# Two output tiles begun by their first halves, with a third PSUM bank

### What does this kernel compute?

```python
zxbcdt = hidden_states @ in_proj_w.T
...
y = y * jax.nn.silu(gate)
yg = y.reshape(b, l, G, GROUP_SIZE)
var = jnp.mean(yg * yg, axis=-1, keepdims=True)
y = (yg * jax.lax.rsqrt(var + EPS)).reshape(b, l, DIN) * norm_w
return y @ out_proj_w.T
```

### Which lines change?

A list `TILE_HALVES` gives the order of the sixteen halves: (0, 0), (1, 0), (0, 1), (1, 1), and from tile 2 on as before. Tile i gathers in bank i % 3, the third being the second bank of `ps_y`. `y_high` and `y_low` of pieces 0 and 1 move ahead of the taps of B and C, and pieces of a first half wait only for pairs 0 to 3. The row sums stand before the fourth half, the root step behind piece 4, and the first two tiles are added behind piece 5. ScalarE waits, ahead of the decays that write `ps_y`, until six tiles are added.

```diff
@@ -167,6 +167,11 @@
+        TILE_HALVES = [(0, 0), (1, 0), (0, 1), (1, 1)] + [(i, half) for i in range(2, 8) for half in range(2)]
+
+        def out_ps(i):
+            return (ps_a[:, 0, :], ps_a[:, 1, :], ps_y[:, 1, :])[i % 3]
+
         def slot_no(g, p):
             return g * (PPG + 1) + p + 2
 
@@ -527,6 +532,7 @@
                             first_tap(x_next, fa, half, cp)
 
                         act.wait_ge(res_added, START + q + 1)
+                        act.wait_ge(tile_added, START + g * 8 - 2)
                         decays(0)
                         tap(0)
                         act.wait_ge(m_ready, q * 2 + 1)
@@ -551,15 +557,17 @@
 
                 def y_high(j):
 
-                    i, half = divmod(j, 2)
-                    act.wait_ge(y_gated, START + g * PPG + PPG)
+                    i, half = TILE_HALVES[j]
+                    act.wait_ge(y_gated, START + g * PPG + (half + 1) * 4)
 
                     act.wait_ge(y_used, START + g * HH + max(j - 1, 0))
                     act.wait_ge(y_lo_ready, START + g * HH + max(j - 1, 0))
                     src = ys[:, half * 4 * SEQ:(half + 1) * 4 * SEQ].rearrange("p (c t) -> p c t", c=4)[:, :, i * P:(i + 1) * P]
-                    eng.activation(y_hi[half][:, :, :], src, ACT.Copy).then_inc(y_hi_ready, 1)
-
-
+                    eng.activation(y_hi[j % 2][:, :, :], src, ACT.Copy).then_inc(y_hi_ready, 1)
+
+
+                y_high(0)
+                y_high(1)
                 act.wait_ge(yoff_done, START + g * PPG + PPG)
                 act.wait_ge(cpar_in[0], (g * 5 + 7) * 16)
                 act.wait_ge(proj[1], slot_no(g, PPG) * 2 + 1)
@@ -569,8 +577,6 @@
                 act.wait_ge(cpar_in[1], (g * 5 + 6) * 16)
                 act.wait_ge(proj[0], slot_no(g, PPG) * 2 + 1)
                 first_tap(b_T, ft, 0, cpar[1])
-                y_high(0)
-                y_high(1)
                 act.wait_ge(proj[0], slot_no(g, PPG) * 2 + 2)
                 first_tap(b_T, ft, 1, cpar[1])
                 act.wait_ge(proj[1], slot_no(g, PPG) * 2 + 2)
@@ -582,7 +588,7 @@
                 silu(c_T, conv_no(g, PPG) + 1)
                 for j in range(2, HH):
                     y_high(j)
-                    if j == 3:
+                    if j == 4:
                         act.wait_ge(rs_step, g * 6 + 2)
                         eng.activation(rs[:, 2, :], rs[:, 1, :], ACT.Sqrt).then_inc(rs_root, 1)
 
@@ -794,37 +800,35 @@
                         dve.wait_ge(y_lo_ready, START + g * HH)
                         eng.scalar_tensor_tensor(out=ys[:, bass.ds(p * SEQ, SEQ)], in0=x_now[:, :], scalar=v[:, DCOL:DCOL + 1], in1=fy,
                                                  op0=ALU.mult, op1=ALU.add).then_inc(res_added, 1)
-                taps_of(c_T, fn, 0, cpar[0], conv_no(g, PPG))
-                taps_of(b_T, ft, 0, cpar[1], conv_no(g, PPG), 1)
-
                 def y_low(j):
 
-                    i, half = divmod(j, 2)
-                    dve.wait_ge(y_gated, START + g * PPG + PPG)
+                    i, half = TILE_HALVES[j]
+                    dve.wait_ge(y_gated, START + g * PPG + (half + 1) * 4)
                     dve.wait_ge(y_hi_ready, START + g * HH + j + 1)
                     dve.wait_ge(y_used, START + g * HH + max(j - 1, 0))
                     src = ys[:, half * 4 * SEQ:(half + 1) * 4 * SEQ].rearrange("p (c t) -> p c t", c=4)[:, :, i * P:(i + 1) * P]
-                    eng.tensor_tensor(y_lo[half][:, :, :], src, y_hi[half][:, :, :].bitcast(F32), ALU.subtract).then_inc(y_lo_ready, 1)
+                    eng.tensor_tensor(y_lo[j % 2][:, :, :], src, y_hi[j % 2][:, :, :].bitcast(F32), ALU.subtract).then_inc(y_lo_ready, 1)
 
                 y_low(0)
+                y_low(1)
+                taps_of(c_T, fn, 0, cpar[0], conv_no(g, PPG))
+                taps_of(b_T, ft, 0, cpar[1], conv_no(g, PPG), 1)
+
                 taps_of(b_T, ft, 1, cpar[1], conv_no(g, PPG), 2)
-                y_low(1)
                 taps_of(c_T, fn, 1, cpar[0], conv_no(g, PPG), 3)
                 for j in range(2, HH):
-                    i, half = divmod(j, 2)
                     y_low(j)
-                    if j == 3:
+                    if j == 4:
 
                         dve.wait_ge(sq_done, g + 1)
                         newton(ps_y[:, 0, 0:8], EPS, 1.0 / GROUP_CH, rs_step, rs_root, g * 6, g + 1)
 
                         eng.memset(sqs[:, :], 0.0).then_inc(sqs_clear, 1)
 
-                    if j >= 3 and half == 1:
-                        for t in ([6, 7] if j == HH - 1 else [i - 1]):
-                            dve.wait_ge(y_used, START + g * HH + 2 * t + 2)
-                            eng.scalar_tensor_tensor(out=acc[:, t, :], in0=ps_a[:, t % 2, :], scalar=rs[:, 4, t:t + 1],
-                                                     in1=acc[:, t, :], op0=ALU.mult, op1=ALU.add).then_inc(tile_added, 1)
+                    for t in {5: (0, 1), 7: (2,), 9: (3,), 11: (4,), 13: (5,), 15: (6, 7)}.get(j, ()):
+                        dve.wait_ge(y_used, START + g * HH + TILE_HALVES.index((t, 1)) + 1)
+                        eng.scalar_tensor_tensor(out=acc[:, t, :], in0=out_ps(t), scalar=rs[:, 4, t:t + 1],
+                                                 in1=acc[:, t, :], op0=ALU.mult, op1=ALU.add).then_inc(tile_added, 1)
                     if j == 2 * TURN_AT + 1:
                         keep_b(g + 1)
                     if j == 2 * TURN_AT + 3:
@@ -1006,32 +1010,30 @@
                 project(ps_n, 1, slot_no(g, PPG), (1,))
 
                 pe.wait_ge(taps, conv_no(g, PPG) * 6)
-                pe.wait_ge(wo_lo_ready, START + g * PPG + PPG)
-                for i in range(8):
-                    if i == 1:
+                for j, (i, half) in enumerate(TILE_HALVES):
+                    if j == 3:
 
                         pe.wait_ge(sq_added, START + g * PPG + PPG)
                         pe.wait_ge(res_added, START + g * PPG + PPG + 1)
                         for t in range(8):
                             ins = eng.matmul(ps_y[:, 0, t:t + 1], sqs[:, t * P:(t + 1) * P], ones[:, 0:1], start=True, stop=True)
                         ins.then_inc(sq_done, 1)
-                    if i >= 2:
-                        pe.wait_ge(tile_added, START + g * 8 + i - 1)
-
-                    if i == TURN_AT:
+                    if half == 0 and i >= 3:
+                        pe.wait_ge(tile_added, START + g * 8 + i - 2)
+
+                    if (i, half) == (TURN_AT, 0):
                         pe.wait_ge(conv_done, conv_no(g, PPG) + 2)
                         turn_b(g + 1)
-                    if i == TURN_AT + 1:
+                    if (i, half) == (TURN_AT + 1, 0):
                         scores_bc(g + 1)
-                    n = 0
-                    for half in range(2):
-                        pe.wait_ge(y_lo_ready, START + g * HH + 2 * i + half + 1)
-                        for k in range(4):
-                            ws = slice((half * 4 + k) * HID, (half * 4 + k + 1) * HID)
-                            for a, w in ((y_hi, wo_hi), (y_hi, wo_lo), (y_lo, wo_hi)):
-                                ins = eng.matmul(ps_a[:, i % 2, :], a[half][:, k, :], w[:, ws], start=(n == 0), stop=(n == 23))
-                                n += 1
-                        ins.then_inc(y_used, 1)
+                    pe.wait_ge(wo_lo_ready, START + g * PPG + (half + 1) * 4)
+                    pe.wait_ge(y_lo_ready, START + g * HH + j + 1)
+                    for k in range(4):
+                        ws = slice((half * 4 + k) * HID, (half * 4 + k + 1) * HID)
+                        for n, (a, w) in enumerate(((y_hi, wo_hi), (y_hi, wo_lo), (y_lo, wo_hi))):
+                            ins = eng.matmul(out_ps(i), a[j % 2][:, k, :], w[:, ws],
+                                             start=(half == 0 and k == 0 and n == 0), stop=(half == 1 and k == 3 and n == 2))
+                    ins.then_inc(y_used, 1)
```

### What does the profiler show before the change?

How to read it: one execution, slowest core, us unless ns; L and a number is a source line. 1 busy time by engine, 2 the same in 40 slices (tenths; PEclk the granted TensorE clock), 3 DMA queues, 4 the chain that set the end, 5 groups by cost and what they waited for, 6 DMA issues and landing times.

```text
span 1670.7 us, 33688 instructions
## 1 busy us (share of the span) xinstructions
PE 1628.3 (97%) x9948; PEld 1381.6 (83%) x9948; DVE 1250.4 (75%) x2256; ACT 1012.5 (61%) x1987; POOL 810.0 (48%) x512
## 2 busy tenths in 40 slices
PE   5699999999999999999999999999999999999999
PEld 4488888888888888888888888888888888888887
DVE  4878884888758885688847887488865888578873
ACT  4467763677437773577626775377734776367751
POOL 3736760466405762166603765056730767136650
PEclk9799999999999999999999999999999999999999
DMA  6154422243303432143212443033420443123411
GB/s 187 41 150 109 119 58 47 78 123 99 83 13 102 118 93 59 32 123 100 81 47 68 122 110 83 0 108 100 115 60 22 122 110 83 47 62 104 128 43 50
DMA packets 96894, 142.04 MB, mean 85 GB/s; under 512 B 36209, under 2 KB 36337, under 8 KB 96753
## 3 DMA queue, kind: packets, MB, share of 16 engines
q1 hardware_dynamic: 96160, 141.26, 31.4%
q10 hardware_dynamic: 720, 0.62, 0.1%
HBM read 136.50 MB, written 5.34 MB: 85 GB/s over the span
## 4 chain that ended last, share of the span: by engine, by line
PE 93%; DVE 4%; DMA 1%; ACT 1%; issue 1%; SPq 0%; DVEq 0%; ACTq 0%
PE ps L848 45%; PE ps L1032 21%; PE ps L999 7%; PE ps L988 6%; PE ps L975 6%; PE ps L963 4%; DVE y_lo L807 1%; PE ps L867 1%; PE ps L1016 1%; DVE b_T L621 1%; PE ps L899 0%; DMA acc<-x_dram 0%; PE ps L858 0%; DMA pair_vectors<-ys 0%; ACT b_T L414 0%
## 5 line engine op out<-in xcount | busy, mean ns | idle before, releaser
L310 POOL TENSOR_TENSOR w_lo<-w_raw,w_hi 128x512 fp32r<-128x512 f32 x150 | 195.4, 1306 | 687.9 <-ACT w_hi L410 669.2
L848 PE MATMUL ps<-xn_hi,w_hi 128*128 128x512 f32 x1184 | 481.4, 407 | 0.0
L848 PE MATMUL ps<-xn_hi,w_lo 128*128 128x512 f32 x1184 | 463.3, 391 | 0.0
L848 PE MATMUL ps<-xn_lo,w_hi 128*128 128x512 f32 x1184 | 462.0, 390 | 0.0
L520 ACT ACTIVATE ps<-rows,vec 128x128 f32<-128x128 f32 x1024 | 308.9, 353 | 76.4 <-DVE ys L795 45.2
L848 PEld LDWEIGHTS ps<-xn_hi,w_lo 128*128 128x128 f32 x1184 | 222.6, 188 | 49.2
L848 PEld LDWEIGHTS ps<-xn_hi,w_hi 128*128 128x128 f32 x1184 | 223.5, 189 | 40.9 <-issue 1.4
L848 PEld LDWEIGHTS ps<-xn_lo,w_hi 128*128 128x128 f32 x1184 | 223.7, 189 | 40.0
L807 DVE TENSOR_TENSOR y_lo<-ys,y_hi 128x512 fp32r<-128x512 f32 x128 | 105.5, 829 | 166.9 <-ACT y_hi L560 166.9
L560 ACT ACTIVATE y_hi<-ys 128x512 fp32r<-128x512 f32 x128 | 78.9, 629 | 220.3 <-PE ps L1032 219.6
L1032 PE MATMUL ps<-wo_hi,y_hi 128*128 128x512 f32 x512 | 203.2, 397 | 5.3 <-DVE y_lo L807 5.3
(11 more groups left out here) (136 smaller groups left out, 2424.0 us busy)
## 6 DMA issues: line engine op xcount, KB each, us to landing
w_raw<-w_in_dram SPq DMA_DIRECT2D x148, 256.0 KB, 3.3
yoff<-exp_cumsum SPq DMA_DIRECT2D x128, 224.0 KB, 3.6
rows<-cumsum_rows SPq DMA_DIRECT2D x64, 256.0 KB, 3.7
wo_raw<-w_out_dram SPq DMA_DIRECT2D x64, 256.0 KB, 2.7
rows<-cumsum_rows SPq DMA_DIRECT2D x64, 192.0 KB, 3.9
rows<-cumsum_rows SPq DMA_DIRECT2D x64, 128.0 KB, 3.9
rows<-cumsum_rows SPq DMA_DIRECT2D x64, 64.0 KB, 4.1
pair_vectors<-ys SPq DMA_DIRECT2D x1, 2112.0 KB, 6.5
```

The costliest lines, as they stand in the source:

```text
L310: eng.tensor_tensor(w_lo[slot][:, :], w_raw[slot][:, :], w_hi[slot][:, :].bitcast(F32), ALU.subtract).then_inc(lo_ready[slot], 1)
L848: ins = eng.matmul(dst[:, h, :], w[slot][:, kt * P:(kt + 1) * P], a[:, kt, h * HALF:(h + 1) * HALF], start=(kt == 0 and n == 0), stop=(kt ...
```

### How fast was the old version?

| what | value |
|---|---|
| median of three runs | 1671.98 us |
| the profiled execution | 1672.45 us, its span 1670.7 us |
| TensorE matmul busy | 1628.3 us (97%) |
| VectorE, ScalarE, GpSimd busy | 1250.4, 1012.5, 810.0 us |
| mean granted TensorE clock | 0.995 |
| output-tile matmuls on the chain that ended last | 21% of the span |

### Did it help?

The kernel needs nearly the same time, 0.33% less.

The changed kernel takes 1666.12 us (median of 7 runs, 1665.94 to 1667.10), against 1672.06 us (7 runs, 1671.05 to 1673.25) for the kernel before. The ratio is 0.9967 with a 95% interval of 0.9956 to 0.9978: 0.33% faster, 5.9 us. The profiled execution spans 1664.6 us (before 1670.7), with the same mean clock of 0.995 and the same number of matmuls, 9948.

What follows compares the result with a forecast made beforehand. TensorE was taken to bound the kernel; 1.06 us a group regained less 0.35 lost at the third piece gave 0.7, 5.6 us in all: 1671.98 - 5.6 = 1666.4 us, range 1664.2 to 1669.8.

Steps and rivals of the forecast that it cites:

- the group's end lost 1.06 us: From last projection matmul to row sums: 6.75 us pass where 5.69 are needed; 1.06 us a group, 8.5 in all, goes.
- only eight times at the tiles: TensorE's waits at the output tiles: once a group for the first low part of y, 5.3 us in all.
- the late low part had two reasons: First low part of y: VectorE reaches it after two sets of taps, then takes 2.90 us, not 0.69, while GpSimd works.
- the third piece is wanted sooner: Second half of tile 0: TensorE comes at about 249.64, its low part at 249.85; a 0.2 us wait returns.
- the last taps at 245.2: VectorE's last taps in a group: start when ScalarE's first tap ends, at 245.2 instead of 247.70.
- The slower restart: TensorE after its wait at the second half of tile 0: some 0.1 us lost a group besides the wait.
- The sum, 0.7 us a group: Net gain over the group: 1.06 - 0.35 = 0.7 us, 5.6 us in all, giving 1666.4 us.
- third bank and moved root step cost nothing: Third bank and root step: they lie where nothing waits and count as zero.
- the third low part to meet a GpSimd operation: Low part for tile 0's second half: 2.90 us instead of 0.69, losing 1.5 us a group, about 1684 us; thought unlikely.

### Why the prediction held

The main cause of the outcome: before, the first output half of each group waited for the low part of its piece of y, because VectorE's subtraction stood still while GpSimd added `ysq` to `sqs` (2.90 us instead of about 0.69), and that lost 1.06 us of TensorE's time a group. The change makes the first two pieces of y (a high part that ScalarE rounds, a low part that VectorE subtracts) over 6 us ahead of their use, so this loss goes; its new order of halves asks sooner for the third piece and loses 0.40 us a group there, which leaves a gain of about 0.65 us a group. With nothing changed in the kernel before but GpSimd's addition held back until the subtraction was done, the subtraction took 0.68 us and the kernel 1663.89 us against 1672.70. The addition of the kernel before, which started 0.03 us ahead of the subtraction at 242.04:

```profile
...
242.01 2.39 POOL L392 TENSOR_TENSOR sqs<-sqs,ysq 128x1024 f32<-128x1024 f32 x1
...
```

Point by point, with the sum of the prediction 1666.4 us and 1666.12 us measured:

- That the group's end lost 1.06 us, 8.5 us in all, and that this goes once the first piece is early: held. With that piece alone moved ahead of the taps, in the old order and with two banks, the kernel took 1663.04 us, and a group 1.08 us less (195.21 against 196.29). But TensorE did not wait only eight times at the tiles: that is the count of its matmul rows, and its weight loads waited sixteen times. Of the 1.06 us, 0.09 was lost at the second piece, whose low part was late behind the first; the early first piece takes this away too.
- That the late low part had two reasons, its place behind the taps and GpSimd: this is the step that missed. The place by itself cost nothing; it only brought the subtraction to start just behind GpSimd's addition. At the same place, with GpSimd out of the way, the part was ready at 243.85, 1.45 us before the first output matmul at 245.30. The sum did not hang on it, since the change moves the piece away from both.
- That the third piece is wanted sooner and 0.35 us a group is lost again there: held, 0.40 us. The prediction had the last taps at 245.2 and low part 2 done at 249.85; the trace has 244.22 and 248.88, and with the 0.97 us by which this group is reached sooner they are 245.19 and 249.85. The wait is 0.29 us instead of 0.2: the matmul starts 0.06 us behind the end of the low part (248.88 to 248.94), a term that the sum lacked. The slower restart is 0.11 us as taken. With the row sums moved into that gap the kernel took 1663.66 us, and a group 0.43 us less than with the change as it is.
- The sum, 0.7 us a group: the trace shows 0.64 (from the length of the groups) to 0.66 (from the matmul count at the group's end), 5.1 to 5.3 us in all where 5.6 was forecast. The measured 5.9 us has an interval of 3.7 to 7.4 us (0.0022 to 0.0044 of 1672) and tells these apart no further; in the two profiled executions 1.0 us of the 6.1 us lies in work ahead of the first group's end that the change leaves alone. That the forecast met the median to 0.3 us is in part luck.
- That third bank and moved root step cost nothing: held. The changed kernel with its row sums earlier and the old order with two banks and one early piece have the same group length to 0.01 us.
- That it was unlikely for the third low part to meet a GpSimd operation, and so to turn the gain into a loss: held, but with 0.69 us to spare. GpSimd's two splits end at 247.50 and that low part starts at 248.19. Not foreseen was that the second low part would meet GpSimd at its new place: the first two took 3.22 us together where two free ones take 1.29, and pushed the first taps to 236.77. It cost nothing, because by 241.50 VectorE had caught up and waited for ScalarE again.

So the new order and the third bank are not what brought the gain. With them alone, and the pieces at their old places, the kernel took 1687.19 us, 14.5 us more than the 1672.70 of the kernel before beside it: in the new order TensorE comes to the third piece without the row sums (1.71 us) in between, and it stood there 1.72 us a group on top of the first wait. An estimated 1 us of this is again GpSimd's hold on the first subtraction, which delays all that VectorE does behind it.

The Trainium skill, SBUF — State Buffer, section "Who interferes with whom", says that a VectorE instruction with two inputs in SBUF contends with a GpSimd instruction that reads SBUF, and that one with at most one SBUF input, outside VectorE's 2-port perf modes, does not. The same section calls the ports that the two engines share an exclusive lock, and says that the order of issue decides which of the two blocks. The traces here agree. The subtraction reads `ys` and `y_hi`, both in SBUF; begun 0.03 us behind GpSimd's addition it took 2.90 us and ended 0.54 us after it, and it took 0.68 us without it. A tap reads one operand in PSUM and one in SBUF. It took 0.75 us while GpSimd's gating ran, and 0.74 us at 244.87, when GpSimd was idle (its addition had ended at 244.40, and its next instruction started at 245.91). Timeline of the kernel before:

```profile
...
237.28 2.42 POOL L382 TENSOR_TENSOR ys<-ys,zs 128x1024 f32 x1 [0.27 <-POOL ys L379]
...
237.81 0.75 DVE L621 SCALAR_TENSOR_TENSOR xc<-ps,cpar,xc 128x510 f32<-128x510 f32 x1
...
244.87 0.74 DVE L621 SCALAR_TENSOR_TENSOR b_T<-ps,cpar,b_T 128x512 f32<-128x512 f32 x1
...
```

### What carries over to other kernels?

When a short operation on the path is far longer in one place than elsewhere, look at what the other engines do at that time before moving it: here one added wait, GpSimd's for VectorE, gave 1.08 us a group, a new order with a third bank and early pieces 0.64. An order that brings a later piece forward sets a new deadline; compute when that piece will be ready, by the length of the chain that makes it, and put independent work of the bounding engine (here the row sums) just in front of it. And a reordering that gains may hold a part that costs: run the parts alone. Here the early first piece alone gave 1.08 us a group, more than the whole change.

### What did the runs show of the hardware?

- The waits of TensorE's matmul rows can be empty while TensorE loses time: in the changed kernel a gap of 0.29 us beyond the pace, at the third low part, was in none of them, as matmul rows are 0.39 us long at a pace of 0.227 us. The waits of its weight loads show it (8 waits, 4.4 us), and so do the matmuls' starts, counted against the pace.
- After a stop TensorE's second matmul starts 0.34 us behind the first instead of 0.227 (248.94 to 249.28), and after the row sums 0.31 us (253.51 to 253.82), where no wait for another engine stands.
- Either engine can be the one that is held up. In the changed kernel GpSimd's addition of `yoff`, 2.12 us before, took 2.37 us when it started at 233.93 while VectorE was at the first low part (233.63, 0.69 us); the second low part, begun at 234.23 behind that addition, took 2.62 us.
